# First FFN layer in matmuls of 256 tokens in place of 512

## The diff under test

Each block of eight matmuls over 512 tokens becomes two rounds of eight over 256 tokens each, into the two halves of the same PSUM bank. Every matmul has a weight load of its own, so each 128x128 block of weights is loaded twice.

```diff
                 w = w1r[g % 3]
-                for k in range(8):
-                    mm = e.matmul(pb[hb % 2][:, :], w[:, k * 512 + hbq * 128:k * 512 + (hbq + 1) * 128],
-                                  n2fm[:, k * T:(k + 1) * T], start=(k == 0), stop=(k == 7))
+                for th in range(2):
+                    t0 = th * (T // 2)
+                    for k in range(8):
+                        mm = e.matmul(pb[hb % 2][:, t0:t0 + T // 2],
+                                      w[:, k * 512 + hbq * 128:k * 512 + (hbq + 1) * 128],
+                                      n2fm[:, k * T + t0:k * T + t0 + T // 2], start=(k == 0), stop=(k == 7))
                 mm.then_inc(pe_done, 1)
                 E_.did("f1", u, hb)
```

## What the kernel has to compute

```python
x = x + _layernorm(_L0_attn_ref(_layernorm(x), ...))   # state-space layer
x = x + _layernorm(_L0_ffn_ref(_layernorm(x), w1, b1, w2, b2))

def _L0_ffn_ref(x, w1, b1, w2, b2):     # x [16, 4096, 1024]
    bw1 = _binarize(w1)                 # alpha * sign(w1), alpha per row; w1 [4096, 1024]
    h = jnp.einsum('bsd,hd->bsh', x, bw1) + b1
    h = jax.nn.gelu(h, approximate=False)
    bw2 = _binarize(w2)                 # w2 [1024, 4096]
    return jnp.einsum('bsh,dh->bsd', h, bw2) + b2
```

## Where the time went without the edit

| | |
|---|---|
| time, median of 3 runs | 2182.54 us (2181.58 to 2183.59) |
| span of the profiled execution, slowest core | 2177.3 us (cores: 2169.9 to 2177.3) |
| TensorE matmuls busy | 2089.6 us, 96%, 9868 instructions |
| TensorE weight loads busy | 978.3 us, 45%, 9868 instructions |
| VectorE / ScalarE / GpSimd busy | 57% / 38% / 17% |
| granted TensorE clock, mean | 0.987 |
| DMA, mean | 111 GB/s |

### Its profile

The page is one execution under the profiler, slowest core; times in us unless marked ns, Lnnn a source line. Parts: engine busy times, 40 slices in busy tenths (PEclk is TensorE's granted clock), DMA queues, the critical chain, the costliest instruction groups (busy, mean ns, idle before and its releaser), DMA issues.

```text
span 2177.3 us, 30336 instructions; the slowest of 8 cores (2169.9 to 2177.3 us)
## 1 busy us (share of the span) xinstructions
PE 2089.6 (96%) x9868; PEld 978.3 (45%) x9868; DVE 1245.5 (57%) x1977; ACT 817.4 (38%) x1016; POOL 376.9 (17%) x776
## 2 busy tenths in 40 slices
PE   4679999999999999999999999999999999999997
PEld 3445544444444444444444444444444444444443
DVE  7725884664747475564748466474747556473403
ACT  6777525143342515233241514334251523324230
POOL 1110212121211212121121212121121212111100
PEclk9889999999999999999999999999999999999999
DMA  8758524333332414334341433333242433422210
GB/s 255 240 152 259 160 58 145 78 127 91 112 97 74 148 51 145 78 117 103 107 111 39 155 78 127 92 112 97 73 149 51 145 78 116 112 83 68 68 39 39
DMA packets 184283, 241.14 MB, mean 111 GB/s; under 512 B 133016, under 2 KB 133182, under 8 KB 183872
## 3 DMA queue, kind: packets, MB, share of 16 engines
q1 hardware_dynamic: 184128, 239.21, 36.8%
HBM read 169.96 MB, written 37.75 MB: 95 GB/s over the span
## 4 chain that ended last, share of the span: by engine, by line
PE 90%; DVE 4%; ACT 2%; issue 2%; DMA 1%; SPq 1%; POOL 0%; DVEq 0%; POOLq 0%; ACTq 0%
PE pb L553 40%; PE pc L571 38%; PE pc L524 5%; PE pb L506 4%; PE pt L472 2%; DVE raw L949 1%; ACT xs L701 1%; DVE raw L951 1%; DMA wst<-w 0%; SPq L244 0%; DVE xs L1051 0%; ACT gel L707 0%; PE pc L506 0%; DVE pool L1043 0%; PE pt L465 0%
## 5 line engine op out<-in xcount | busy, mean ns | idle before, releaser
L553 PE MATMUL pb<-n2fm,w1r 128*128 128x512 bf16 x4096 | 907.2, 381 | 7.6 <-ACT gel L772 6.3
L571 PE MATMUL pc<-w2r,gel 128*128 128x512 fp8e4 x4096 | 896.0, 379 | 0.0
L553 PEld LDWEIGHTS pb<-n2fm,w1r 128*128 128x128 fp8e4 x4096 | 401.5, 98 | 490.4 <-issue 18.7
L571 PEld LDWEIGHTS pc<-w2r,gel 128*128 128x128 bf16 x4096 | 400.8, 98 | 483.6 <-issue 0.6
L772 ACT ACTIVATE gel<-pb,b1col,a1col 128x512 bf16<-128x512 f32 x512 | 396.9, 776 | 472.7 <-PE pb L553 471.9
L742 ACT ACTIVATE pool<-pool,rsn 128x1024 f32<-128x1024 f32 x128 | 158.1, 1235 | 806.9 <-POOL rsn L374 806.9
L369 POOL TENSOR_SCALAR te<-mv 128x1 f32<-128x1 f32 x256 | 103.7, 405 | 1702.6 <-DVE mv L955 1665.8
L1064 DVE TENSOR_TENSOR pool<-pc,a2rep 128x1024 f32<-128x1024 f32 x64 | 78.2, 1221 | 398.5 <-PE pc L571 398.0
L372 POOL TENSOR_TENSOR rsn<-te,mhalf 128x1 f32<-128x1 f32 x256 | 167.7, 655 | 38.6 <-POOL te L369 1.2
L1043 DVE TENSOR_TENSOR pool<-pc,n1tm 128x1024 f32<-128x1024 f32 x64 | 78.4, 1224 | 141.3 <-PE pc L524 140.8
L1051 DVE TENSOR_TENSOR xs<-xs,pool 128x1024 f32<-128x1024 f32 x64 | 78.4, 1225 | 100.4 <-ACT pool L742 99.2
(11 more groups left out here) (118 smaller groups left out, 1048.5 us busy)
## 6 DMA issues: line engine op xcount, KB each, us to landing
w1r<-scr_w SPq DMA_DIRECT2D x128, 512.0 KB, 3.5
xs<-x SPq DMA_DIRECT2D x64, 512.0 KB, 7.3
out<-xs SPq DMA_DIRECT2D x64, 512.0 KB, 3.0
xl<-x SPq DMA_DIRECT2D x60, 512.0 KB, 5.2
gel<-w SPq DMA_DIRECT2D x32, 512.0 KB, 6.2
wst<-w SPq DMA_DIRECT2D x24, 512.0 KB, 6.3
scr_w<-xs SPq DMA_DIRECT2D x8, 512.0 KB, 6.5
pool<-w SPq DMA_DIRECT2D x8, 512.0 KB, 5.2
```

The costliest lines, as they stand in the source:

```text
L553: mm = e.matmul(pb[hb % 2][:, :], w[:, k * 512 + hbq * 128:k * 512 + (hbq + 1) * 128], n2fm[:, k * T:(k + 1) * T], start=(k == 0), stop=(k ...
L571: mm = e.matmul(pcm[m % 2][:, ng * 512:(ng + 1) * 512], gel[:, hb * T + m * 128:hb * T + (m + 1) * 128], w2r[:, hb * H + ng * 512:hb * H + ...
```

## Timing with the edit

Run time stayed within half a per cent, up by 0.34%.

The changed kernel takes 2189.23 us, median of 6 runs, against 2182.06 us before: a ratio of 1.0034 with a 95% interval of 1.002 to 1.0048. That is 7.2 us more, and the interval reaches from 4.4 to 10.5 us. In some executions one half of the chip's cores gets a lower clock (here one run of each kernel, 2594.27 us before and 2480.74 after); such runs are left out of every ratio and average and of the times of the experiments, and without them the medians here are 2181.58 and 2189.22 us.

A forecast was written before the change was run, and what follows sets the result against it. The prediction took TensorE to bound the kernel, busy for 96% of the span. It added 10.6 us (4096 added matmuls at 2.6 ns) to 2182.5 us, giving 2193 us, with a range of 2182 to 2213 us.

The forecast's parts named there:

- the excess over the columns is paid by each matmul: First-layer matmuls on TensorE: about 2.6 ns each beyond the columns whatever the width, so 109.3 ns at 256 columns, 218.5 a pair.
- it might go with the columns or the real clock: Strongest opposing case for first-layer matmuls: a pair still takes 215.9 ns, time stays 2182.5 us; chance of within 0.2%: 0.2.
- 2193 us, 10.6 us more: Whole kernel: 4096 added first-layer matmuls at 2.6 ns each add 10.6 us to 2182.5 us; chance of slower by over 0.2%: 0.78.
- the weight loads stay hidden: TensorE's first-layer weight loads, 4096 more of them: a pipeline whose latency is expected to stay hidden under the matmuls.
- the margin is 11 ns, as a load of 98 ns must fit under a matmul of 109: First-layer weight loads on TensorE: each 98 ns load must hide under 109 ns, leaving 11 ns, load queue about 90% covered.
- a possible term of 16 us for loads that stick out: First-layer weight loads: if each sticks out by 2 ns per matmul, another 16 us; not expected.
- ScalarE, the waits and the clock don't change: ScalarE's 776 ns gelu stays off the path against a 1.73 us block; all waits are kept; granted clock full, 2.4 GHz.

## Review

### Why the prediction was right in its mechanism, and where its sizes were off

**The main cause.** The kernel became 7.2 us slower (2182.06 to 2189.23 us, ratio 1.0034, interval 1.002 to 1.0048) because TensorE bounds it, the change adds 4096 matmuls, and each matmul costs 2.5 ns beyond its columns, whatever its width. The same first-layer work in the steady part takes 215.9 ns as one matmul of 512 tokens, 2 x 109.2 ns as two of 256, and 4 x 55.8 ns as four of 128. A unit of 512 tokens takes 124.32, 124.96 and 126.24 us in these kernels: steps of 0.64 and 1.92 us, which are 256 and 768 added matmuls at 2.5 ns. The kernel with 128 tokens took 2210.96 us, 1.43% over before. The mean span of the eight cores, averaged over the runs of each kernel, says the same: 2174.6 us with 512 tokens (in the runs made beside the experiments), 2183.8 with 256 and 2204.1 with 128, so 9.2 and 29.5 us more, where 4096 and 12288 matmuls at 2.5 ns are 10.2 and 30.7.

One thing stays open. Every matmul in these kernels has a weight load of its own (9868 of each before, 13964 of each after). The runs show that a load added alone costs nothing; they don't tell whether a matmul without a load of its own would cost the 2.5 ns too.

**Said: the excess over the columns is paid by each matmul.** Right. The prediction read it as 215.9 - 213.3 = 2.6 ns from one width alone, and held against it that it might go with the columns or the real clock, which would have left the time where it was. With three widths this is settled: an excess in proportion to columns would have made the 128-token matmul 54.0 ns (215.9 / 4), and it took 55.8. Nor does it hang on the clock that is assumed: between 128 and 512 columns a matmul grows by 160.0 ns (from 55.84 to 215.87), 0.4167 ns per column, which is 2.4 GHz and leaves 2.5 ns; 256 columns then come to 109.2 ns, as measured. The Trainium skill, page "TensorE: Matmul & The Clock Gate", section "Wait — 56ns, not 53.3ns?", states a fixed cost of about 2.5 ns per matmul at the 2.4 GHz clock; the traces here agree at all three widths.

**Said: 2193 us, 10.6 us more.** The direction held and the measured 7.2 us is inside the range, but the one term of the sum was too large: 10.6 us lies just above the interval of 4.4 to 10.5. Two parts of the difference are shown. The cost is 2.5 ns and not 2.6, so 4096 matmuls are 10.2 us. And short stalls of the kernel before shrink as the first layer gets slower, for which the sum had no term: over 13 repeated units they fell from 0.9 us to 0.55, and with 128 tokens to nothing. From the first to the last second-layer matmul, a stretch of 15 units and so of 9.6 us at 0.64 each, the eight cores of one execution take 1917.4 us before and 1926.2 after on average: 8.8 us more, from 7.7 on core 0 to 9.7 on core 7. What is left between 8.8 and the timed 7.2 us is inside the interval and isn't explained further. The start-up could hide as much: the first second-layer matmul starts between 238.4 and 246.8 us over the eight cores of one execution before, and between 239.8 and 248.4 after. The metric is the slowest core, so this spread of 8 us enters the time.

**Said: the weight loads stay hidden.** Right, and shown by adding loads alone. One more load for each of the 4096 matmuls of 512 took 2177.94 us, 0.9988 of before, with the matmuls still 215.9 ns apart. One more for each of the 8192 matmuls of 256 gave a ratio of 1.0037, like the change itself (1.0034), with 22.71 us for 208 matmuls in both.

**Said: the margin is 11 ns, as a load of 98 ns must fit under a matmul of 109.** This step was wrong. The 98 ns is how long one load is in flight, not how long it keeps the next one out. With 128 tokens a load and a matmul come every 55.8 ns, both loads and matmuls overlap among themselves, and nothing is lost. The prediction had the sign of this in the trace of the kernel before: eight loads lay within 0.78 us, and each takes 138 ns by this row (the second figure after the bar):

```profile
L465 PEld LDWEIGHTS pt<-id,n2tm 128*128 128x128 bf16 x32 | 3.1, 138 | 15.1 <-issue 15.1
```

It still kept the margin and a possible term of 16 us for loads that stick out, which makes 2209 us of a range that reached to 2213. The same page of the Trainium skill, section "Back-to-back issue gap", gives about 81 ns for a stream of load and matmul pairs at 128 columns; here such pairs come every 55.8 ns, and the measurement decides.

**Said: ScalarE, the waits and the clock don't change.** Right, but for the short stalls above. A gelu is 776 ns before and after, the first layer waits 6.3 us for it in both, and the granted clock in the steady part is 1.00 in both.

### What to carry to other kernels

Where TensorE is the bound, read the excess per matmul as (length of a run of them / count) - columns / clock, and multiply it by the number of matmuls added or removed: 2.5 ns x 4096 is 10 us here, half a per cent of 2182. The recorded duration of a weight load says nothing of how densely loads can come; set the distance between loads against the distance between matmuls instead. Here loads down to one per 54.6 ns cost nothing; what a removed load would give back, no run tried. When a kernel's start-up varies by several microseconds from core to core, measure a small change from unit to unit in the trace, where 13 units with the same matmuls repeated here within 0.2 us in 1617. Where the engine that bounds the kernel also has short stalls, a slower stretch can shrink them, and the added time comes out below cost times count: here 8.8 us for 9.6.

### What the runs showed of the hardware

- Loads overlap each other: with 128-column matmuls, 16384 loads of 98 ns each sum to 1606 us but cover only 927.9 us of TensorE's load rows, and the matmuls run at 55.8 ns.
- Two full loads (one bf16, one fp8) under each 256-column matmul, 54.6 ns per load, cost nothing that the trace shows: 109.2 ns per matmul with one load and with two.
- Two matmuls in a row on the same weights get two loads (8192 in the record) and run no faster than with changing weights: 22.71 us for 208 in both orders.
- Adding 4096 loads and no matmuls made the kernel 0.12% faster (interval 0.02% to 0.22%). In the profiled execution the gain lies ahead of the repeated units, and the mean span of the eight cores over the runs fell by only 1.1 us (2174.6 to 2173.5). The cause is open.
